# Orders of instructions on ScalarE, VectorE and GpSimd in the last batch of a pipelined attention and FP4 feed-forward kernel

**Trace summary.** The page is one execution under the profiler, slowest core; times in us unless marked ns, Lnnn a source line. Parts: engine busy times, 40 slices in busy tenths (PEclk is TensorE's granted clock), DMA queues, the critical chain, the costliest instruction groups (busy, mean ns, idle before and its releaser), DMA issues.

```text
span 1037.1 us, 19938 instructions
## 1 busy us (share of the span) xinstructions
PE 1003.4 (97%) x6414; PEld 910.6 (88%) x6414; DVE 897.5 (87%) x1877; ACT 581.0 (56%) x1448; POOL 754.0 (73%) x973
## 2 busy tenths in 40 slices
PE   5799999999999999999999999999999999999996
PEld 4588998999999999999999999999999999989885
DVE  7979888899888889888888988889888888978886
ACT  2554656555565655556655564655556565555543
POOL 5876868768686867868677686876868686766654
PEclk9899999999999999999999999999999999999999
DMA  8020202101111201201021010210111010000000
GB/s 301 1 72 11 63 11 83 41 13 61 42 57 37 61 17 36 83 21 52 21 74 39 22 61 11 82 42 21 52 41 60 34 63 16 16 21 22 21 12 26
DMA packets 28246, 47.21 MB, mean 46 GB/s; under 512 B 2800, under 2 KB 21488, under 8 KB 26224
## 3 DMA queue, kind: packets, MB, share of 16 engines
q1 hardware_dynamic: 27056, 44.64, 13.6%
q10 hardware_dynamic: 1088, 1.31, 0.4%
HBM read 37.55 MB, written 8.39 MB: 44 GB/s over the span
## 4 chain that ended last, share of the span: by engine, by line
PE 83%; POOL 6%; DVE 5%; issue 4%; DMA 1%; ACT 0%; POOLq 0%; SPq 0%; DVEq 0%; ACTq 0%
PE ps_g L471 11%; PE ps_g L473 11%; PE ps_g L472 11%; PE ps_oy L471 8%; PE ps_oy L473 8%; PE ps_oy L472 8%; PE ps_t L480 8%; PE ps_s L471 5%; PE ps_s L472 5%; PE ps_s L473 5%; POOL h L1932 2%; PE ps_oy L480 1%; POOL prob L2029 1%; DMA xin<-x_t 1%; PE ps_oy L612 1%
## 5 line engine op out<-in xcount | busy, mean ns | idle before, releaser
L1932 POOL TENSOR_TENSOR h<-h,hsc 128x704 f32<-128x704 f32 x252 | 202.6, 817 | 59.9 <-DVE h L1426 28.8
L2029 POOL TENSOR_TENSOR prob<-prob,decay_t 128x512 f32<-128x512 f32 x128 | 163.6, 1293 | 5.4 <-ACT prob L973 5.0
L471 PE MATMUL ps_oy<-v_h,pt_h 128*128 128x256 f32 x512 | 150.2, 293 | 1.1 <-DVE first_down L1328 1.1
L471 PE MATMUL ps_g<-wgu_h,xqt_h 128*128 128x480 f32 (+1 forms) x380 | 149.4, 393 | 0.6 <-issue 0.4
L473 PE MATMUL ps_oy<-v_h,pt_l 128*128 128x256 f32 x512 | 144.6, 282 | 0.0
L472 PE MATMUL ps_oy<-v_l,pt_h 128*128 128x256 f32 x512 | 144.6, 282 | 0.0
L473 PE MATMUL ps_g<-wgu_h,xqt_l 128*128 128x480 f32 (+1 forms) x380 | 142.5, 375 | 0.0
L472 PE MATMUL ps_g<-wgu_l,xqt_h 128*128 128x480 f32 (+1 forms) x380 | 142.5, 375 | 0.0
L471 PE MATMUL ps_s<-k_h,q_h 128*128 128x512 f32 x256 | 105.5, 412 | 5.8 <-POOL q_l L1908 5.8
L471 PEld LDWEIGHTS ps_oy<-v_h,pt_h 128*128 128x128 f32 x512 | 97.4, 190 | 4.7 <-DVE pt_l L1444 3.0
L472 PE MATMUL ps_s<-k_l,q_h 128*128 128x512 f32 x256 | 101.1, 395 | 0.0
(11 more groups left out here) (250 smaller groups left out, 3040.6 us busy)
## 6 DMA issues: line engine op xcount, KB each, us to landing
rope_t<-rope SPq DMA_DIRECT2D x15, 1024.0 KB, 5.3
xres<-x SPq DMA_DIRECT2D x64, 128.0 KB, 2.0
out<-yout SPq DMA_DIRECT2D x63, 128.0 KB, 1.7
xin<-x_t SPq DMA_DIRECT2D x15, 512.0 KB, 4.2
first_rope<-rope SPq DMA_DIRECT2D x2, 512.0 KB, 9.5
decay_t<-decay SPq DMA_DIRECT2D x1, 960.0 KB, 14.1
first_down<-w_down SPq DMA_DIRECT2D x1, 704.0 KB, 12.2
first_gate_up<-w_gate SPq DMA_DIRECT2D x2, 256.0 KB, 6.0
```

What stands on the lines that cost most here:

```text
L471: pe.matmul(dst, a_h, b_h, start=(start and i == 0), stop=False)
L1932: return tt(blocks(dst), blocks(src), sc[:, which, at:at + n].unsqueeze(2).to_broadcast([P, n, QB]), ALU.mult)
L2029: tt(prob[:, keys], prob[:, keys], decay_t[:, lo:lo + CW], ALU.mult).then_inc(decayed, 1)
```

**Timings so far.**

| what | value |
|---|---|
| median of 3 runs | 1037.71 us (1037.67 to 1038.79) |
| profiled execution | 1038.84 us, span in the profile 1037.1 us |
| TensorE matmuls (PE) | 1003.4 us, 97% of the span |
| VectorE (DVE) | 897.5 us, 87% |
| GpSimd (POOL) | 754.0 us, 73% |
| ScalarE (ACT) | 581.0 us, 56% |
| chain that ended last | PE 83%, POOL 6%, DVE 5%, issue 4%, DMA 1% |
| granted TensorE clock | 0.995 |

**Computes.**

```python
def reference(X, W_Q, W_K, W_V, w_gate, w_up, w_down):       # X is 8 x 1024 x 256
    Q = xpos(X @ W_Q)                                        # rotary embedding with a scale
    K = xpos(X @ W_K, downscale=True)
    V = X @ W_V
    p = softmax(einsum('bqd,bkd->bqk', Q, K), axis=-1)
    p = p * 0.9 ** abs(n - m)                                # decay by distance, after the softmax
    x = layernorm(X + einsum('bqk,bkv->bqv', p, V))
    # fp4_linear: both operands rounded to FP4 in blocks of 16, scale = max / 6
    gate, up = fp4_linear(x, w_gate), fp4_linear(x, w_up)    # 256 -> 704
    h = silu(gate) * up
    return layernorm(x + fp4_linear(h, w_down))              # 704 -> 256
```

**Change tried.** It changes the order of calls in the branch `s // NT == NB - 1` on ScalarE, VectorE and GpSimd; no operation, size or wait is altered, and TensorE's list stays as it was. In order of the hunks:

```diff
 # ScalarE
                     probs_high(prev, 0)
+                    probs_high(prev, 1)
                     r2_squares(end)
-                    probs_high(prev, 1)
                     x1_high(gu)
                     h_magnitude(dn)
                     r1_mean(prev)
+                    if turned is not None:
+                        rotated_high(*turned)
                     r1_squares(prev)
+                    tanh(gu, 0)
                     exponential(now)
-                    tanh(gu, 0)
                     output(end)
                     h_high(dn, 0)
-                    if turned is not None:
-                        rotated_high(*turned)
                     h_high(dn, 1)
 # VectorE
                     h_shift(dn)
                     h_grid(dn)
+                    gated(gu, 0)
                     first_norm(prev)
                     x_max(prev)
-                    gated(gu, 0)
                     x_scales(prev)
                     silu(gu, 0)
 # GpSimd
                     r2_variance(end)
-                    r2_inverse(end)
                     x_quantised(gu)
-                    r2_shift(end)
                     if turned is not None:
                         rotate(*turned, 1)
                     h_units(dn)
+                    r2_inverse(end)
+                    r2_shift(end)
                     r1_variance(prev)
                     r1_inverse(prev)
                     h_quantised(dn, 0)
                     h_copied(dn)
                     h_quantised(dn, 1)
                     decay_half(now, 0)
                     x_units(prev)
+                    decay_half(now, 1)
                     if turned is not None:
                         rotated_low(*turned)
-                    decay_half(now, 1)
```

**After the run.** New time over old: 0.9984, so close to no change.

In twelve runs of each on the same chip the changed kernel took 1036.79 us (median; 1035.81 to 1038.43) and the kernel before 1038.47 us (1037.67 to 1039.50). The ratio is 0.9984, with a 95% interval of 0.9976 to 0.9992: about 1.7 us faster. The profiled execution took 1036.91 us, with a span of 1035.1 us (before: 1038.84 and 1037.1).

What follows compares the result with a forecast made beforehand. TensorE was taken to set the pace of the last batch. From 1037.71 us, the 1.91 us wait less 0.55 us of new waiting gave a gain of about 1.35 us: 1036.4 us, range 1035.2 to 1037.8.

Steps and rivals of the forecast that it cites:

- the wait of 1.9 us: Step 57: TensorE's 1.91 us wait for the second decay goes once the decay runs before the q_l subtraction.
- Within 0.2%: Whole kernel: time changes by no more than 0.2% (2.1 us) either way; chance 0.81.
- what the early cast costs: Step 57: q_h cast before r1_squares makes TensorE wait about 0.55 us more at its transposes of h.
- The slip of GpSimd's chain: Step 57: r1_squares ends about 0.6 us later; variance, inverse and the h_quantised group slip with it.
- An earlier h_units: Step 57: takes back some 0.35 us of the delay from the 1.05 us q_h cast.
- nothing more returned: After the changed place: decays still end ahead of TensorE, so no further loss comes back beyond 0.55 us.
- The steady steps: The five steps after the branch's first: next to nothing to give, as TensorE sets the pace.
- The feared side: Five steps each lose 0.5 us through later exponential or r2_shift, cast costs 1.05 us: 1039.4 us; slower by over 0.2%: 0.04.
- The tail only shifted: Tail: simply shifts, no gain of its own; faster by over 0.2% would need one, chance 0.15.

Runs made afterwards that it cites:

- the change without the swap: The whole change, but on GpSimd the q_l subtraction stays ahead of the second decay; 1038.80 us, ratio 1.0005 to the kernel before.
- the kernel with the other orders alone: The kernel before with only probs_high, tanh, gated, r2_inverse and r2_shift moved, in all six steps; 1037.93 us, ratio 0.9996.

**Why the prediction was right, and where its sum was not.**

**The cause.** The kernel is 1.7 us faster (ratio 0.9984) because in step 57 GpSimd now decays the second half of the probabilities before it forms q_l, the low part of the rotated queries, which no product needs before step 60. With that single call moved and all else as before the kernel took 1036.18 us against 1038.06 us, the same ratio of 0.9984; with everything of the change but that call it took 1038.80 us, no gain at all. In the traces the second decay started at 917.14 us before and at 914.99 us after, and the wait of 1.9 us that TensorE had for it is gone. This was forecast.

**Direction and size.** Forecast were 1036.4 us and a gain of about 1.35 us; measured were 1036.79 us and 1.68 us between the medians, 1.57 us in the one distance of the traces that changed, from the last down product of tile 53 to that of tile 54 (15.79 to 14.22 us). The median of before had itself moved from 1037.71 to 1038.47 us with more runs, so the gain is the fairer comparison. "Within 0.2%" held, but not by much.

**The wait was mis-sized.** The sum of the forecast was the wait less what the early cast costs, 1.91 - 0.55. It took 1.91 us for the wait, the idle time of the matmul row. By the starts behind it, moving the one call alone brought the scores 2.16 us closer, and the whole change took 1.57 + 0.55 = 2.12 us; the weight loads' own row before showed 2.15 us. A row of matmuls is drawn longer than the distance to the next one: with 512 columns they start 0.23 us apart and are drawn 0.39 us long. So the idle time seen in that row is too short by some 0.2 us, and the distance of starts is the better measure.

**The slip of GpSimd's chain held.** The cast of q_h ahead of r1_squares (ScalarE's squares for the first layer norm) was to delay these by 0.6 us, the rounding of h with them, and TensorE by 0.55 us. GpSimd's h group came at 911.25 instead of 911.03 in an execution that ran 0.34 us ahead, so 0.56 us later, and TensorE's next product behind the transposes of h, gate_up(gu, 2), followed the down product by 2.95 instead of 2.40 us. Both parts of that number were smaller than forecast. An earlier h_units was to take back 0.35 us, and with the orders for all six steps alone 0.19 us came back; the cast by itself cost 0.75 us, where 0.55 and 0.35 make 0.9. That the total was right is partly luck.

**What the prediction did not see: the next limit.** Against the kernel before its sum holds on the measured sizes: 2.12 - 0.55 = 1.57 us up to the scores, and from there to the down product 7.77 us in both traces, so nothing more returned. But it read the 0.55 us as a loss that the early cast brings, and the whole change with the cast put back was therefore expected to be 0.6 us or more faster. It took 1036.28 us, ratio 0.9982 against 0.9984, and the same distance 14.14 us against 14.22 us. There TensorE came to the scores 0.75 us sooner, but then waited for pt_l, the low part of the transposed probabilities, which VectorE makes: its first product with V started 7.73 us after the down product of tile 53, against 7.91 us in the whole change, where it did not wait. In its old place the cast stands between the two casts of h and VectorE sits idle 0.53 us for the second; in the new place that idle time is gone, but h itself comes later. The two cancel on VectorE, which began this pt_l 7.00 us after the down product with the cast in its old place and 6.97 us with it early:

```profile
917.48 0.69 DVE L1444 TENSOR_TENSOR pt_l<-ps_t,pt_h 128x512 fp32r<-128x512 f32 x1
```

(That is the whole change, whose down product is at 910.51 us.) While TensorE was held up by the decay, a late pt_l hurt nobody; with the decay early it is the next limit, and the cast's own place is worth 0.08 us. A cast behind both casts of h, which would spare both delays, was not tried. ScalarE works off its list in order, as the Trainium skill states in "TensorE: Matmul & The Clock Gate", section "Architectural detail: the array is 16× 32×32, not 1× 128×128", for ScalarE and VectorE ("strict FIFO"); the trace of before agrees, with the 1.05 us cast of q_h at 913.46 us and the second cast of h behind it at 914.41 us.

**The steady steps gave nothing, as forecast.** Steps 59 to 62 take 13.46 to 13.49 us before and 13.48 to 13.49 us after. With only the orders that act in all six steps the kernel took 1037.93 us, ratio 0.9996 (0.9987 to 1.0005). TensorE is the reason: windows of one steady step, the first before and the second after, show its busy time equal to the stretch while the others have room.

```profile
957.00:970.50 13.50, 13.50 (x89) 12.14 (x88) 11.53 (x29) 7.68 (x23) 8.51 (x14) 1.00 0.06 20
```

```profile
955.00:968.50 13.50, 13.50 (x88) 12.14 (x88) 11.63 (x28) 7.66 (x24) 8.48 (x15) 1.00 0.07 20
```

Columns: length, then busy us of PE, PEld, DVE, ACT and POOL. The clock and the share of the DMA engines stand behind them. One small thing the new orders left as it was, five waits of the weight loads for pt_l, 1.7 us in all, in both traces:

```profile
PEld ps_oy L471 <- DVE pt_l L1444: 1.7, 5, 0.4
```

The busy row hides them, but the starts show them: in each of steps 59 to 62 the first product with V follows the last score by 0.33 or 0.34 us and the second follows the first by 0.22 or 0.23 us, where 0.23 and 0.12 us stand in the neighbouring steps without the wait. That is about 0.2 us in a steady step, 0.9 us in the four, so the forecast that these steps have next to nothing to give was too low by that much. Whether an order of VectorE that gives pt_l earlier would win it was not tried.

**The feared side did not come.** The later exponential and the later r2_shift were to cost, at worst, some 0.5 us in each steady step; none of them got longer by more than 0.03 us. The tail only shifted, as forecast (between its last down products 10.51 and 7.06 us before, 10.48 and 7.06 us after).

**What to carry to other kernels.**

When a branch is ordered for its steady state, look for the one step in it that carries something extra: here the new orders won nothing in the steps that rotate nothing, and one call in the odd one held the whole gain. In that step, put what the busiest engine fetches next ahead of what is needed three steps later. And before a second delay is priced as lost time, ask which engine TensorE would wait for next without it: 0.75 us saved ahead of the scores were worth 0.08 us at the end, because VectorE was no earlier. When two views of a wait are compared, look where the wait lies: one execution that runs 1.4 us ahead brings waits of the tail into the same window.

**What the runs showed of the hardware.**

TensorE's clock can fall in the midst of a full pipeline. In one traced execution of the change without the swap, a wait of 1.89 us, with earlier waits of 0.26 and 0.25 us for h, was followed by a granted clock of 0.54 from 918.0 to 920.5 us and of 0.63 to 922.0 us, and cost 1.55 us. The kernel with the other orders alone had the 1.89 us wait without the short ones and kept 1.00, and so did the kernel before with its 1.91 us (and one of 0.17 us); the whole change had the two short ones without the long one and kept 1.00. The level is the lower of the two, 1.2 GHz. Only one execution of that kernel was traced, so how often the clock falls there, and whether the short waits matter, stays open. The spans of its eleven executions, 1036.0 to 1037.9 us, say nothing on it, as those of the kernel before spread as widely (1035.5 to 1037.6 us).

The same code can also lose time to the clock at the start of an execution, and this is where the leads between the traces come from. In all six traces TensorE works at the lower level in its first products from about 31 us on, after an idle stretch (5.80 us in that of before). In the trace of before the clock is back at the full one only after 37 us, in that of the change without the swap before 35 us, in front of any changed order. The same eight transposes, in the first and in the second:

```profile
34.46 1.94 PE L480 MATMUL ps_g<-ident_sb,first_gate_up 128*128 128x128 f32 x8 [0.25 <-DVE v_l L1297]
```

```profile
34.47 1.07 PE L480 MATMUL ps_g<-ident_sb,first_gate_up 128*128 128x128 f32 x8 [0.26 <-DVE v_l L1297]
```

The products behind them start at 36.05 and 35.29 us, and with the scores at either level the difference has grown to 1.44 us when the first weight products start (38.20 and 36.76 us); 1.4 us of it is still there at tile 52. Against a gain of 1.7 us that is a large difference between two executions, and a reason to compare single traces by the distances of one step.
